# A softmax's denominators ahead of a step's fourth score, in a decoder layer

## What was changed

`body` of TensorE calls `add_term` before the fourth score of the step, not after it. The calls of `some` around it keep their places by number. Nothing else differs: the banks, the semaphores and the orders of the other engines stay.

```diff
                     for step, group in due(weigh_slot, s, g, late):
                         weigh(group, p if step < s else 1 - p, step)
                     some(4, 6)
+                    for i, group in due(term_slot, s, g, late):
+                        add_term(group, i)
+                    some(5, 6)
                     if not late:
                         scores(g, p, s, 3)
-                    some(5, 6)
-                    for i, group in due(term_slot, s, g, late):
-                        add_term(group, i)
                     some(6, 6)
```

## What the kernel has to compute

```python
att = jnp.einsum('bhqd,bhkd->bhqk', q, k) * scale
att = jnp.where(causal[None, None], att, -jnp.inf)
y = jnp.einsum('bhqk,bhkd->bhqd', jax.nn.softmax(att, axis=-1), v)
attc = jnp.einsum('bhqd,bhkd->bhqk', qc, kc) * scale
y = y + jnp.einsum('bhqk,bhkd->bhqd', jax.nn.softmax(attc, axis=-1), vc)
```

## Where the time went without the edit

| | |
|---|---|
| median of 3 runs | 3405.95 us (3403.07 to 3409.41) |
| profiled execution: its time, its span | 3401.81 us, 3400.2 us |
| TensorE busy, over the span | 3051.1 us (90%), mean granted clock 0.949 |
| VectorE, ScalarE, GpSimd busy | 2094.9 us (62%), 1667.3 us (49%), 1823.0 us (54%) |
| denominators' matmuls | 1152, from 1122.6 to 2938.2 us of the span |

### Its profile

One profiled execution on the slowest core, in us unless ns is written; L12 is line 12 of the kernel. 1 busy time (PEld: TensorE's weight loads), 2 busy tenths in 40 slices (PEclk: granted clock), 3 DMA queues, 4 the chain that ended last, 5 costly groups with the idle time before them and its releaser, 6 DMA issues. The chain is left out here.

```text
span 3400.2 us, 60666 instructions
## 1 busy us (share of the span) xinstructions
PE 3051.1 (90%) x18229; PEld 1298.6 (38%) x18230; DVE 2094.9 (62%) x4127; ACT 1667.3 (49%) x3230; POOL 1823.0 (54%) x826
## 2 busy tenths in 40 slices
PE   6998998998998899999999999999999999587391
PEld 3444444444442333333333333333333333133150
DVE  5434433433437677787777777877777777077246
ACT  4232222222222567676666666666666676354012
POOL 2010010010004789897988889888979898632305
PEclk8999999999996999999999999999999999799695
DMA  5032032141146757544654665465547544443456
GB/s 189 25 139 83 32 142 73 44 142 61 55 155 140 211 111 155 124 103 111 149 113 99 135 134 116 104 144 124 111 102 156 126 99 94 136 153 111 161 173 210
DMA packets 208865, 411.97 MB, mean 121 GB/s; under 512 B 39103, under 2 KB 107633, under 8 KB 192562
## 3 DMA queue, kind: packets, MB, share of 16 engines
q1 hardware_dynamic: 179858, 244.67, 24.7%
q0 software_dynamic: 28704, 163.40, 21.6%
HBM read 174.92 MB, written 114.84 MB: 85 GB/s over the span
## 5 line engine op out<-in xcount | busy, mean ns | idle before, releaser
L973 POOL TENSOR_TENSOR pool_sum<-pool_sum,prob 128x2048 f32<-128x2048 f32 (+2 forms) x352 | 1429.0, 4060 | 202.2 <-ACT prob L1159 184.3
L1187 DVE TENSOR_REDUCE part_cross<-ps_max 128x1 f32<-128x400 f32 (+1 forms) x2048 | 1014.9, 565 | 291.8 <-PE ps_max L1035 288.8
L1159 ACT ACTIVATE prob<-ps_score 128x512 f32<-128x512 f32 (+4 forms) x1984 | 955.4, 572 | 419.2 <-PE ps_score L1050 317.5
L1035 PE MATMUL ps_max<-ks,qs 96*128 96x400 f16 (+5 forms) x2816 | 899.6, 341 | 26.8 <-DMA qs<-qc_scratch 15.8
L1050 PE MATMUL ps_score<-qs,ks 97*128 97x512 f16 (+4 forms) x2432 | 869.3, 368 | 36.2 <-issue 25.4
L1035 PEld LDWEIGHTS ps_max<-ks,qs 96*128 96x128 f16 x2816 | 275.8, 98 | 562.9 <-DVE part_cross L1187 291.9
L1187 DVE TENSOR_REDUCE part_self<-ps_max 128x1 f32<-128x512 f32 (+3 forms) x768 | 375.7, 548 | 118.7 <-PE ps_max L1035 81.6
L1069 PE MATMUL ps_y<-prob,vs 128*32 128x512 f32 (+4 forms) x3968 | 444.1, 561 | 0.0
L1050 PEld LDWEIGHTS ps_score<-qs,ks 97*128 97x128 f16 (+1 forms) x2432 | 240.4, 99 | 281.5 <-ACT prob L1159 101.5
L603 DVE SCALAR_TENSOR_TENSOR strips<-ps,b_heads,strips 128x512 f16<-128x512 f32 (+1 forms) x160 | 110.5, 703 | 197.3 <-ACT strips L509 197.0
L1159 ACT ACTIVATE pool_sum<-ps_score 128x512 f32<-128x512 f32 x256 | 139.9, 599 | 169.9 <-PE ps_score L1050 154.7
(11 more groups left out here) (250 smaller groups left out, 4286.2 us busy)
## 6 DMA issues: line engine op xcount, KB each, us to landing
dma_sum<-prob POOLq DMA_DIRECT2D x112, 1024.0 KB, 7.8
ks<-kc_scratch SPq DMA_DIRECT2D x51, 400.2 KB, 9.0
rec<-rec_scratch SPq DMA_DIRECT2D x256, 64.0 KB, 2.0
qs<-qc_scratch SPq DMA_DIRECT2D x102, 128.0 KB, 8.6
vs<-vc_scratch SPq DMA_DIRECT2D x17, 768.0 KB
kc_scratch<-strips SPq DMA_DIRECT2D x32, 400.2 KB, 3.0
vc_scratch<-v_out SPq DMA_DIRECT2D x48, 256.0 KB, 2.3
qs<-q_scratch SPq DMA_DIRECT2D x96, 128.0 KB, 4.8
```

The lines of the kernel that those rows point to most:

```text
L973: pool.tensor_tensor(total[0:k, :, f:BANK], total[0:k, :, f:BANK], home(s)[0:k, :, f:BANK], ALU.add)\
L1035: last = pe.matmul(bank[:, 0:n_k], qs[a][p][0:HL, c, h, t * P:(t + 1) * P], ks[a][p][0:HL, h, k0:k0 + n_k], start=True, stop=True)
L1159: act.activation(home(s)[0:k, h, f:BANK], ps_score[0:k, n % SCORES, f:BANK], ACT.Exp, scale=SCALE / WEIGHT ** 2).then_inc(prob_ready, 1)
L1187: dve.tensor_reduce(part[a][:, u, i:i + 1], bank[:, 0:n_k], AX.X, ALU.max).then_inc(max_done, 1)
```

## Timing with the edit

The edit cost 0.75% of the run time.

The kernel takes 3431.64 us (median of 6 runs, 3427.28 to 3433.08) against 3405.82 us before (6 runs): a ratio of 1.0075, 95% interval 1.0062 to 1.0088. That is 25.8 us more: slower, and inside the predicted range, with two thirds of the predicted 38 us.

What follows compares the result with a forecast made beforehand. The prediction took TensorE to set the pace where the change acts. Losses of 33 us and 9 us, less some 4 us, gave +38 us on about 3405 us: 3444 us, range 3414 to 3464 us.

Steps and rivals of the forecast that it cites:

- TensorE sets the pace, so that its lost time isn't given back: Between 2000 and 2400 us TensorE is busy for 387 of 400 us; time it loses there is not given back.
- No denominators fall into a step that takes values, so that nothing is put side by side: By the plan's slots (16, 20, 33, 41) no denominators share a step with values; no two such groups become neighbours.
- An earlier place doesn't start the denominators earlier, since they wait for the second exponential: Denominators need the bank of the step's second score, so they wait for its exponential; 41 such waits are counted.
- Behind the denominators the next step's third score waits until the fourth exponential and the copy are done, 0.8 us later than before: That score needs the bank the denominators' copy frees; it goes from 2027.41 to about 2028.2 us: 0.8 us lost.
- 41 sums at 0.8 us and 23 at 0.4, less 4 us: 38 us: Over 4 sums in 16 groups: 33 us plus 9 us, less some 4 us for sums ending in narrow diagonal steps.
- The diff only puts the fourth score, and a maximum or two, behind the denominators: In TensorE's queue only these matmuls go behind the denominators; no work is added or removed.

## Review

### Why the prediction was right in sign and half again too large

The main cause of the 25.8 us (3405.82 to 3431.64 us, 1.0075, 1.0062 to 1.0088) is that the denominators stand in TensorE's order ahead of the fourth score, while in the ring of three banks and in ScalarE's order they still stand behind it. It is shown from three sides. Denominators moved alone, with the maxima left in place, cost 13.6 us (1.0039). With the ring and ScalarE brought into the new order, 15 of the 26 us were gone (3416.18 us). With a bank of their own for the denominators the whole change cost nothing (3473.64 against 3475.77 us); but there the maxima have one bank less, and their waits hide other losses too. The rest comes from a second thing that the diff does, the order of the maxima: it lengthens steps without denominators by 10 us in the traces of all four kernels that were run with it and with four banks for the maxima. Alone it costs only 2.7 us (1.0010), as part of it is given back in other waits; with the denominators moved, more.

A step's length is taken here from the start of its first score to that of the next step's.

- *TensorE sets the pace, so that its lost time isn't given back.* Right in the main: between 2000 and 2400 us it is busy for 386 us after the change and 387 before, but gets 2617 matmuls done in place of 2652. But some of the loss is given back, a term that the prediction put at nothing. The first score of five groups waits some 5 us for something that the profile doesn't name, and these waits went from 25.4 to 21.8 us in all; the denominators of the first sum wait less for GpSimd. By the median of each step over the groups the steps grow by 38.5 us, but summed as they are by 30.4.
- *No denominators fall into a step that takes values, so that nothing is put side by side.* Nothing in the runs speaks against it; the values behind the denominators follow in the next step, in every trace read.
- *An earlier place doesn't start the denominators earlier, since they wait for the second exponential.* Right for the fourth sum of a group: 1.66 us after the step's first score, and 1.65 before. 56 of the 64 sums have such a wait, in place of 41. For the second sum it is only nearly so: in the group read, the denominators start 0.12 us earlier, 1.55 us into the step and not 1.67, and what was moved behind them takes more than that.
- *Behind the denominators the next step's third score waits until the fourth exponential and the copy are done, 0.8 us later than before.* Right for the fourth sum: 0.96 us from the matmul behind the denominators to that score before, 1.74 after, and 63 waits of scores for that copy in place of 14. The Trainium skill, in "PSUM — Partial Sum Buffer" under "Engine vs sequencer instructions", calls ScalarE's queue strict FIFO; the trace agrees, as the copy (2043.50 us) starts only behind the fourth exponential (2043.00 us), while before the change it started 0.22 us after the matmul behind the denominators (2026.45 to 2026.67 us), which would be 2042.62 us here.
- *41 sums at 0.8 us and 23 at 0.4, less 4 us: 38 us.* This is the term that was mis-sized. A wait for an exponential, which 41 sums had, isn't yet the full loss. By the lengths of the steps only the fourth sum loses 0.78 us (11.9 us in 15 groups); the second loses 0.44 (7.0 us in 16); the third, which before the change waits for GpSimd's sum in 8 of 16 groups, 0.64 on average (10.3 us); the first, in a step of narrow scores with exponentials of 0.28 us, nothing (-1.9 us). Together 27.3 us, before the other steps.
- *The diff only puts the fourth score, and a maximum or two, behind the denominators.* This step was wrong. Of the four steps with denominators only the fourth sum's has a maximum that goes behind them, and the diff also puts a maximum or another such job ahead of the fourth score in 419 of the 608 steps, most of them without denominators. With that order alone ScalarE waits 0.22 us longer for a fourth score in step 17 of a group (counted from 0), and TensorE 0.21 us longer in step 18. The cost is small alone (3409.51 against 3406.86 us), but with the denominators ahead it is some 10 us: 1.0070 of the kernel before with the maximum ahead of them, 1.0039 with it behind the fourth score, each to about 0.0016.

So part of the size is luck. The denominators, from which the forecast of 38 us was added up, cost 13.6 us when moved alone, about a third of it; the order of the maxima, which the sum doesn't have, brought the result nearer.

What stays open: the two halves alone cost 13.6 and 2.7 us, 16 of the 26, and the intervals of these ratios are 3 to 5 us either way. By the medians of the steps the halves grow by 34.5 of 38.5 us; some 3 us of the rest lie in the fourth sum, where a maximum comes between the denominators and the fourth score. How much is given back differs from run to run, and what TensorE waits for at the start of the five groups wasn't traced. Nor was the change tried with both the ring in order and the maxima left in place.

### What to carry to other kernels

Where buffers are handed round in a ring, the order in which one engine fills them, the numbers of the ring and the order in which the other engine empties them are one thing: to move work in one of the three means to move it in all, or to give it a buffer of its own. When work moves past other work in an in-order queue, ask what the passed work covered: in the fourth sum's step a score and a maximum, 0.19 us each, ran inside the denominators' wait and cost nothing there; behind the denominators they lengthen the step by 0.39 us. And read a diff of a loop for what it does in the iterations that the title doesn't speak of.

### What the runs showed of the hardware

Taking one of four banks from the maxima and giving it to the denominators cost 2.1% (3475.77 us, 1.0190 to 1.0224), more than the whole change, though VectorE is busy for only 293 of the 400 us from 2000 us on (305 before). With a ring of three the maxima made TensorE wait 0.30 us ahead of one matmul after the other in the step read, and over the whole execution the weight loads of the maxima sat idle for VectorE's cross-attention maxima for 440.3 us in place of 291.9. So a mean share of busy time says little on how many banks a ring needs.
